# A vision tower with a product-key memory: the last two heads of a trip finished inside the next trip, the reader begun eight ticks in

## The diff under test

`trip` no longer ends with the drain. It starts with the last two heads of the trip before as its `scaled` and `last`, so that the first of them is summed and the second scaled at the tick of the new trip's first head (the scaling spread over three ticks), and the second is summed at the tick of the second head (tick 5). The first trip has nothing to take over and the drain stands once, behind the last trip. The reader's 96 steps, which were one a tick, are spread over ticks 8 to 95. The first two trips are written out instead of a loop of two.

```diff
--- before.py
+++ after.py
@@ -93,6 +93,7 @@
 STEPS = ND * CHUNKS // 2
 DSTEPS = STEPS + 3
 QUIET = 5
+LATE = 8
 RING = 2
 GROUP = 4
 
@@ -120,9 +121,11 @@
     run(front(0, 0, -1), PIECES)
     run(images, STAGES)
 
-    def trip(i, images, ahead, read):
-
-        last = scaled = scaling = None
+    def trip(i, images, ahead, read, carried=True):
+
+        t = TRIP * i - 1
+        scaled, last = ((t, TRIP - 1, HV - 2), (t, TRIP - 1, HV - 1)) if carried else (None, None)
+        scaling = None
         for b in range(TRIP):
             t, nxt = TRIP * i + b, ahead(b)
             keys = dense(t, b, nxt is not None)
@@ -132,7 +135,7 @@
                 run(images, 1)
                 run(keys, max(steps - 1, 0))
                 run(nxt, 1)
-                run(read, 1)
+                run(read, share(b * TICKS + k - LATE, 2 * READS, TRIP * TICKS - LATE))
                 g = k * NG // TICKS
                 off = k - -(-g * TICKS // NG)
                 if off == 0:
@@ -143,20 +146,21 @@
                     head(*last)
                 elif off <= 3:
                     run(scaling, share(off - 1, TOPK, 3))
-        total(*scaled)
-        run(scale(*last), TOPK)
-        total(*last)
-
-    def full_trip(i, read):
-        trip(i, pair(i + 1), lambda b: front(TRIP * i + b + 1, (b + 1) % TRIP, i), read)
+
+    def full_trip(i, read, carried=True):
+        trip(i, pair(i + 1), lambda b: front(TRIP * i + b + 1, (b + 1) % TRIP, i), read, carried)
 
     PAIRS = B // 2
-    with eng.Fori(0, 2) as i:
-        full_trip(i, None)
+    full_trip(0, None, False)
+    full_trip(1, None)
     with eng.Fori(0, PAIRS - 3) as r:
         full_trip(r + 2, reader(r, TRIP * (r + 2)))
     for i in range(PAIRS - 1, NTILES // TRIP):
         trip(i, None, lambda b: front(TRIP * i + b + 1, (b + 1) % TRIP, None) if TRIP * i + b + 1 < NTILES else None, reader(i - 2, TRIP * i))
+    t = NTILES - 1
+    total(t, TRIP - 1, HV - 2)
+    run(scale(t, TRIP - 1, HV - 1), TOPK)
+    total(t, TRIP - 1, HV - 1)
     run(reader(PAIRS - 1, NTILES), 2 * READS)
```

## The program it belongs to

```python
def _L1_ffn_ref(x, Wq_pk, pk_keys, Wq, keys_table, values_table, Wo):
    q = (x @ Wq).reshape(b, n, HEADS, DIM) * DIM ** (-0.5)        # 8 heads of 64
    kv_scores, indices = _pk(x, Wq_pk, pk_keys)                    # 16 best of 64 * 64 keys, softmax
    ind = indices + offsets[None, None, :, None]
    k = jnp.einsum('bnhk,bnhkd->bnhd', kv_scores, keys_table[ind])
    v = jnp.einsum('bnhk,bnhkd->bnhd', kv_scores, values_table[ind])
    sim = jnp.einsum('bihd,bjhd->bhij', q, k)
    sim = jnp.where(causal, sim, neg)
    attn = jax.nn.softmax(sim, axis=-1)
    out = jnp.einsum('bhij,bjhd->bhid', attn, v)
    return out.transpose(0, 2, 1, 3).reshape(b, n, HEADS * DIM) @ Wo
```

## Baseline

| | before |
|---|---|
| median of 3 runs | 16016.99 us (16003.01 to 16017.46) |
| profiled execution, its own time | 15986.38 us |
| its span | 15984.6 us |
| TensorE matmul busy | 11799.9 us (74%) |
| VectorE busy | 9507.4 us (59%) |
| ScalarE busy | 8139.4 us (51%) |
| GpSimd busy, nearly all indirect DMAs (L1099) | 11293.7 us (71%) |
| mean granted TensorE clock | 0.631 |

### One profiled run, no edit

One profiled execution on the slowest core, in us unless ns is written; L12 is line 12 of the kernel. 1 busy time (PEld: TensorE's weight loads), 2 busy tenths in 40 slices (PEclk: granted clock), 3 DMA queues, 4 the chain that ended last, 5 costly groups with the idle time before them and its releaser, 6 DMA issues. The chain is left out here.

```text
span 15984.6 us, 238759 instructions
## 1 busy us (share of the span) xinstructions
PE 11799.9 (74%) x63618; PEld 9959.9 (62%) x63618; DVE 9507.4 (59%) x35131; ACT 8139.4 (51%) x24928; POOL 11293.7 (71%) x11093
## 2 busy tenths in 40 slices
PE   6777777778777777777777777777777777777644
PEld 5666666666666666666666666666666666666533
DVE  4666666666565656665656656566666565666542
ACT  2555555555555555555555555555545555555432
POOL 1777777777777777777777777777777777777774
PEclk6666666666666666656666666666666665665555
DMA  1222222222222222222222222222222222222221
GB/s 40 72 69 76 72 70 71 72 74 68 73 72 69 72 73 69 73 72 69 72 73 69 74 72 72 69 72 75 67 73 71 69 73 73 69 73 71 74 74 45
DMA packets 599282, 1121.81 MB, mean 70 GB/s; under 512 B 279137, under 2 KB 284595, under 8 KB 597654
## 3 DMA queue, kind: packets, MB, share of 16 engines
q0 software_dynamic: 354816, 727.37, 18.1%
q1 hardware_dynamic: 242966, 377.42, 7.8%
HBM read 1042.37 MB, written 63.72 MB: 69 GB/s over the span
## 5 line engine op out<-in xcount | busy, mean ns | idle before, releaser
L1099 POOL DMA_INDIRECT G<-in_table,rows_at x11088 | 11293.4, 1019 | 4522.5 <-issue 3305.2
L1019 ACT ACTIVATE GW<-G,weight 128x128 f32<-128x128 f32 x11088 | 3643.3, 490 | 775.8 <-DMA G<-in_table,rows_at 416.0
L1452 DVE SCALAR_TENSOR_TENSOR E<-ps_d,E 128x256 f32<-128x256 f32 x1584 | 667.5, 421 | 2727.5 <-ACT E L999 2718.8
L748 PE MATMUL ps_a<-T,E 128*128 128x128 f32 x6336 | 1630.3, 404 | 339.5 <-DVE E L1452 334.2
L1469 DVE TENSOR_REDUCE kv_sum<-GW 128x128 f32<-128x2048 f32 x693 | 1577.3, 2276 | 455.2 <-ACT GW L1019 455.2
L748 PEld LDWEIGHTS ps_a<-T,E 128*128 128x128 f32 x6336 | 1321.4, 290 | 538.3 <-issue 519.4
L760 PE MATMUL ps_d<-sT,c_pick 128*128 128x128 f32 x6336 | 1480.9, 379 | 16.3 <-ACT sims L982 16.3
L911 ACT ACTIVATE P_hid<-ps,nb,rq 99x99 f32<-99x99 f32 (+1 forms) x2048 | 948.5, 476 | 815.8 <-DVE nb L1210 793.1
L760 PEld LDWEIGHTS ps_d<-sT,c_pick 128*128 128x128 f32 x6336 | 1328.7, 291 | 47.7 <-issue 47.7
L594 PE MATMUL ps<-v,PT 99*99 99x64 f32 x6144 | 823.7, 290 | 362.6 <-DVE O L1219 362.6
L594 PEld LDWEIGHTS ps<-v,PT 99*99 99x99 f32 x6144 | 772.0, 209 | 389.6 <-DVE O L1219 389.2
(11 more groups left out here) (220 smaller groups left out, 23866.2 us busy)
## 6 DMA issues: line engine op xcount, KB each, us to landing
T<-dense_rows SPq DMA_DIRECT2D x792, 256.0 KB
G<-in_table,rows_at POOLq DMA_INDIRECT x11088
kv_rows<-kv_sum SPq DMA_DIRECT2D x99, 512.0 KB
r_kv<-kv_rows SPq DMA_DIRECT2D x64, 792.0 KB
pix<-in_pixT SPq DMA_DIRECT2D x66, 594.0 KB, 8.2
xb<-xn_rows SPq DMA_DIRECT2D x99, 32.0 KB
r_h<-h_rows SPq DMA_DIRECT2D x64, 49.5 KB
r_x<-xn_rows SPq DMA_DIRECT2D x64, 49.5 KB
```

The costliest lines, as they stand in the source:

```text
L748: mm = nc.tensor.matmul(ps_a[:, h * 2 * D:(h + 1) * 2 * D], E[(n - 2) % 3][:, a * TILE:(a + 1) * TILE], T[at2 // GROUP % RING][:, at2 % GR ...
L1019: ins = nc.scalar.activation(scaled_rows[:, :, j], rows[:, j * 2 * D:(j + 1) * 2 * D], ACT.Copy, scale=weight[b][:, g, j:j + 1])
L1099: pool.indirect_dma_start(G[(b * NG + g) % SLOTS][:, j * 128:(j + 1) * 128], None, c["table"], bass.IndirectOffsetOnAxis(ap=rows_at[b][:, ...
```

## Timing with the edit

New time over old: 0.9508, so faster.

| | before | after |
|---|---|---|
| median | 16017.22 us (16003.01 to 16021.56, 4 runs) | 15227.27 us (15218.52 to 15231.69, 4 runs) |
| ratio, 95% interval | | 0.9508 (0.9491 to 0.9524) |
| span of the profiled execution | 15984.6 us | 15216.7 us |
| TensorE matmul busy | 11799.9 us | 11867.7 us |
| GpSimd busy | 11293.7 us | 11362.4 us |

The kernel became 790 us faster, more than twice the 302 us forecast. The length of a steady trip is the mean over trips 5 to 28, from the first E activation of a trip to that of the next (E is the tile of exponentials of the densely computed head, which ScalarE writes 16 times a tile). If all 29 trips with a reader gained the 26.9 us of the steady ones, they would make 780 of the 790 us.

A forecast was written before the change was run, and what follows sets the result against it. In-order work of the engines other than GpSimd sets the time, gathers nearly the bound; 13.4 us less 3 us, about 10 us at some 30 boundaries, gives 300 us: 16017 to about 15715 us, range 15560 to 15890 us.

The forecast's parts named there:

- the boundary: Trip's end: removing the serial drain frees 13.4 us of TensorE idle, net about 10 us, at some 30 of 32 boundaries.
- the reader's compression as a cost: 96 reader steps on 88 ticks: some ticks carry two, counted as part of the 3 us given back.
- 3 us given back: Loss per boundary from sixteen scalings between the ticks' other work and doubled reader steps, out of 13.4 us.
- The ceiling: GpSimd's 995.5 us of waits for ScalarE as the most to gain; no more than half expected.
- The feared slowdown: Doubled reader steps and late r_kv load stop engines 17 us instead of 13.4 a boundary: about 16130 us; slower, chance 0.05.

## Review

### Why the prediction was wrong

The direction was right and the size was not: forecast were 302 us, from 10 us at the boundary of two trips, and measured 790 us, from 27 us a trip. Some words first: the reader is the final attention of a pair of images, whose 96 steps run among the 96 ticks of a trip; the pair is the tower's work on two other images in the same ticks; the drain is the scaling and summing of a trip's last two heads at its end.

**The main cause of the measured outcome is the new place of the reader's steps against the rest of the work; the carried heads come second.** With the reader's steps alone put on ticks 8 to 95 and the drain kept, the kernel took 15396 us, 626 us less than before and 20.8 us less a trip. With the heads carried and the reader started at tick 0 in 25 of 29 trips, it took 15683 us, 340 us less; about 8 us a trip where the reader starts at tick 0, while its four late trips make 115 us of the 340. Together the two make about 29 us a trip, and 29.8 us separate the two kernels when half the gathers are left out (473.5 and 443.7 us a trip). With all gathers 26.9 us of it show.

**What bounds the kernel.** It was said that the other engines' in-order work sets the time and that the gathers are close behind. That held: with half its gathers the kernel before still took 473.5 us a trip, against 474.1. GpSimd, busy for 71% of the span, followed the others. After the change the gathers lead by a little: in the steady trips GpSimd has no wait on ScalarE above 0.3 us left, and halving the gathers there takes off 3.5 us a trip. The Trainium skill, Perfetto Trace Analysis, section Optimization Strategy, advises to look for the gaps on the most contended engine and what holds them. On GpSimd that led to an upper end that held: 995.5 us of waits before, 99.9 us after, and 790 us gained. The section Identifying the Most-Contended Engine of the same page of the Trainium skill says to optimize the most contended engine, that with the highest occupancy, first; here the runs with half the gathers differ from it, since in the steady trips of the kernel before less work on that engine gave 0.6 us a trip.

**The step that failed: the reader's compression as a cost.** The prediction counted the late start for the load that it takes off TensorE's path (5.56 us idle at the trip's end) and wrote the placing of the 96 steps on 88 ticks down as a loss, part of 3 us given back. The load's whole share is 5.1 us a trip (15857 us with the reader's loads left out), close to what was read. But moving the steps saved a further 15.5 us a trip: without any load in either, the kernel with the late start took 15387 us and the one without it 15857 us. It is not the free ticks behind the drain, because a reader that keeps ticks 0 to 7 and rests on 8 to 15 took 15399 us. Nor is it that some ticks have no step and others two, because a reader with eight such free and eight doubled ticks, but never more than a step off its old place, took 15981 us. That leaves the shift: which reader step shares a tick with which of the other steps. The gain is also found where no tick is free. Around tick 48, where the reader's second image began together with the pair's second image, ScalarE's eighth and ninth E of the trip's second tile of tokens (E holds the exponentials of the dense head, written 16 times a tile of tokens) lay 8.57 us apart or more in each of 24 trips, with loads and without. With the reader shifted, whether it started late or paused on ticks 8 to 15, they lay 2.07 us apart at most in each of 24 trips.

There the trace shows what a bad meeting is. A pair's image and a reader's image have 48 steps each, and both began together, at tick 0 and tick 48. The kernel before around tick 48, the eighth E at 7138.31 and the ninth at 7146.89 (timeline; start us, us, engine line, [idle before <-releaser]):

```profile
7134.14 0.72 SPq L427 DMA_DIRECT2D xn_rows<-xn  x2
...
7136.06 0.30 SPq L476 DMA_DIRECT2D r_kv<-kv_rows  x1
...
7138.31 0.40 ACT L999 ACTIVATE E<-ps_d 128x256 f32<-128x256 f32 x1
...
7139.53 1.82 DVE L1412 TENSOR_TENSOR sims<-sims,pairs 128x1600 f32<-128x1600 f32 x1
...
7141.38 1.82 DVE L1413 TENSOR_REDUCE rowf<-sims 128x32 f32<-128x1600 f32 x1
7143.12 0.35 DVE L1162 COPY xT<-ps 64x198 f32<-64x198 f32 x1
7143.21 0.51 PE L792 MATMUL ps_r<-c_ident,r_x 99*64 99x99 f32 x2 [2.95 <-DMA r_kv<-kv_rows]
7143.39 1.80 DVE L1408 TENSOR_TENSOR sims<-iota,placef 128x1600 f32<-128x1600 f32 x1
...
7145.12 0.35 DVE L1481 COPY r_xT<-ps_r 64x198 f32<-64x198 f32 x1
7145.61 0.84 PE L808 MATMUL ps_r<-c_ident,r_kv 99*64 99x99 f32 x4 [0.36 <-DVE r_xT L1481]
...
7146.49 0.49 ACT L1037 ACTIVATE r_kT<-ps_r 64x396 f32<-64x396 f32 x1 [5.91 <-PE ps_r L808]
7146.89 0.36 ACT L999 ACTIVATE E<-ps_d 128x256 f32<-128x256 f32 x1
```

The reader's start is a chain over three engines, TensorE, VectorE and ScalarE (turn, copy r_xT, turn, copy r_kT), and here VectorE's copy of it stands behind an operation of 1.80 us. ScalarE is idle for 5.91 us, and the ninth E, which has nothing to do with the reader, starts 8.6 us after the eighth. SyncE issues the load only after the store of the finished pair, 7 us ahead of its use. The Trainium skill, DMA: Bandwidth & Descriptors, section Anatomy of one DMA — SWDGE (gpsimd) path, has a DMA's semaphore waits happen on the issuing sequencer before dispatch; the load right behind the stores at 7134.14 agrees with that. The changed kernel, first with its eighth and ninth E, then with the reader's start, which now falls around tick 53:

```profile
6785.56 0.40 ACT L1003 ACTIVATE E<-ps_d 128x256 f32<-128x256 f32 x1
...
6787.63 0.41 ACT L1003 ACTIVATE E<-ps_d 128x256 f32<-128x256 f32 x1
...
6804.65 0.54 PE L796 MATMUL ps_r<-c_ident,r_x 99*64 99x99 f32 x2
...
6805.86 0.41 ACT L1003 ACTIVATE E<-ps_d 128x256 f32<-128x256 f32 x1
...
6806.07 1.82 DVE L1417 TENSOR_REDUCE rowf<-sims 128x32 f32<-128x1600 f32 x1
...
6809.52 0.35 DVE L1485 COPY r_xT<-ps_r 64x198 f32<-64x198 f32 x1
...
6810.04 0.87 PE L812 MATMUL ps_r<-c_ident,r_kv 99*64 99x99 f32 x4
...
6810.94 0.49 ACT L1041 ACTIVATE r_kT<-ps_r 64x396 f32<-64x396 f32 x1 [1.72 <-PE ps_r L812]
...
6813.10 0.40 ACT L1003 ACTIVATE E<-ps_d 128x256 f32<-128x256 f32 x1
```

The copy of r_xT comes even later after its turn (4.9 us, before 1.9 us), but the turn itself did not wait, one E starts ahead of the rest of the chain, and ScalarE is idle for 1.72 us ahead of r_kT. The E behind the chain follows the one ahead of it by 7.24 us here (6805.86 to 6813.10); these two, the eleventh and twelfth of the tile, lay 8.8 us apart in the kernel before. Over the whole run ScalarE's waits for the turns of r_kv, four an image, fell from 1299.3 us to 758.6 us. These waits are not the whole of the gain: without loads they came to 1108.6 us, with the late start to 762.9, but with the pause on ticks 8 to 15 still to 1021.5, and that kernel gained as much (458 against 471 us). This one meeting is shown; the other stretches, of which some grew (the first four intervals between E's of the third tile: 26.1 to 30.4 us), were measured only as sums, and how much each meeting gives was not taken apart. Other doubled ticks under the same shift were not tried, and a shift of constant size without any doubled tick was not run.

**The step that was mis-sized: the boundary.** Forecast were 13.4 us of TensorE's idle time less 3 us given back. From the last E of a trip to the first of the next it was 56.3 us before and is 39.5 us now, 16.8 us less. The idle time of one engine ahead of two instructions was less than what the stretch across the boundary lost. Part of the 16.8 us comes from the reader's shift: with the late start alone the stretch was 44.9 us, with the heads alone carried 47.7 us. What the scaling costs in its new place, in the first ticks, was not measured by itself.

**The ceiling.** The 995.5 us of waits on ScalarE were named as the most that could be had, with the remark that no more than half of it would come. That remark had no row behind it; 895.6 us of it went.

**The feared slowdown** by doubled steps of the reader exists in a small size: on every twelfth tick and without a shift, they cost 124 us (15981 against 15857 us). In the change, if they cost anything, the shift outweighed it.

### What to carry to other kernels

Where several in-order chains are woven tick by tick and their periods are equal (here 48 steps each), moving one by a few ticks can be worth more than taking out its wait for a load (15.5 against 5.1 us a trip here); measure the placement as a variable, at a few shifts, and don't book it as neutral. Ask of a nearly bound engine's waits what share the change can reach, and take the whole as the upper end of the range; then leave part of that engine's work out in both kernels, which shows at once who sets the pace on each side. A load that stands behind the stores of another chain in one queue should be asked for some ticks ahead of its use: here it was issued 7 to 8 us ahead and cost 5.1 us a trip.

### What the runs showed of the hardware

The gathers kept their own pace in both kernels: 0.944 us median for one and 0.3 us between two where nothing held them, and the mean rose only from 1.019 to 1.025 us while TensorE's busy share rose from 74% to 78%. The mean granted clock of TensorE was 0.631 of full speed in both profiled executions, and 0.64 from 3000 to 13000 us in both, so no part of the 790 us is seen to come from the clock. The same holds without the reader's loads: 0.64 in that stretch with the late start and without it.
